# Four graph layers in one kernel: in the attention with heads of 32, TensorE makes a row ahead in mid-head and GpSimd its selection a whole head ahead

**Trace summary.** One profiled execution on the slowest core, in us unless ns is written; L12 is line 12 of the kernel. 1 busy time (PEld: TensorE's weight loads), 2 busy tenths in 40 slices (PEclk: granted clock), 3 DMA queues, 4 the chain that ended last, 5 costly groups with the idle time before them and its releaser, 6 DMA issues. The chain is left out here.

```text
span 1208.7 us, 19260 instructions
## 1 busy us (share of the span) xinstructions
PE 1035.1 (86%) x7446; PEld 803.1 (66%) x7446; DVE 713.2 (59%) x1125; ACT 450.3 (37%) x760; POOL 258.3 (21%) x190
## 2 busy tenths in 40 slices
PE   4899974999995879888999999999999967568883
PEld 3688731899994458646747668576785745368883
DVE  4373267889894545185225645355463536599964
ACT  4631045576753420242223323233332324444532
POOL 1000003587980000050000000000000020167870
PEclk9799986999997789978799999999999988779997
DMA  7000010000000000101200000000000000000001
GB/s 291 8 1 1 1 37 0 2 1 0 0 2 28 1 0 1 41 23 32 64 1 1 1 0 0 0 0 0 0 0 1 1 16 5 0 2 1 0 2 47
DMA packets 13771, 18.39 MB, mean 15 GB/s; under 512 B 3485, under 2 KB 11576, under 8 KB 13698
## 3 DMA queue, kind: packets, MB, share of 16 engines
q1 hardware_dynamic: 13426, 17.20, 4.2%
q10 hardware_dynamic: 272, 0.26, 0.1%
HBM read 16.07 MB, written 1.39 MB: 14 GB/s over the span
## 5 line engine op out<-in xcount | busy, mean ns | idle before, releaser
L1216 DVE SCALAR_TENSOR_TENSOR gat8h_neg<-gat8h_row,gat_hj,g_AT 128x586 f16<-128x586 f32 (+1 forms) x176 | 146.9, 914 | 20.1 <-PE gat8h_ag L1072 15.6
L1063 PE MATMUL gat8h_ag<-gat8h_vv,gat8h_neg 128*128 128x260 f16 x792 | 146.1, 276 | 10.3 <-ACT gat8h_vv L1164 10.3
L1065 PE MATMUL gat8h_ag<-gat8h_vv,g_AT 128*128 128x130 f16 x792 | 141.3, 221 | 0.0
L2041 PE MATMUL steps_sums<-g_AT,ggnns_nm 128*128 128x512 f16 (+1 forms) x660 | 129.0, 354 | 7.7 <-DVE ggnns_nm L2266 4.8
L2068 PE MATMUL steps_gate<-steps_uv,ggnns_gw 128*128 128x512 f32 (+1 forms) x540 | 125.8, 372 | 0.0
L1434 DVE SCALAR_TENSOR_TENSOR gat3h_neg<-gat3h_row,gat_hj,g_AT 128x1354 f16<-128x1354 f32 x72 | 111.2, 1619 | 8.1 <-ACT gat3h_copied L1395 7.7
L1307 PE MATMUL gat3h_ag<-gat3h_vv,gat3h_neg 128*128 128x132 f16 x968 | 95.1, 225 | 17.9 <-POOL gat3h_neg L1352 9.7
L2041 PEld LDWEIGHTS steps_sums<-g_AT,ggnns_nm 128*128 128x128 f16 x660 | 63.4, 98 | 70.6 <-DVE ggnns_nm L2266 5.9
L2068 PEld LDWEIGHTS steps_gate<-steps_uv,ggnns_gw 128*128 128x128 f32 x540 | 95.6, 189 | 16.4
L1307 PEld LDWEIGHTS gat3h_ag<-gat3h_vv,gat3h_neg 128*128 128x128 f16 x968 | 90.7, 100 | 22.2 <-POOL gat3h_neg L1352 10.7
L1726 POOL TENSOR_TENSOR g_x<-g_x,g_m2b 128x256 f32<-128x256 f32 x11 | 7.5, 713 | 422.0 <-issue 422.0
(11 more groups left out here) (366 smaller groups left out, 1899.8 us busy)
## 6 DMA issues: line engine op xcount, KB each, us to landing
cos_space<-in_adj_dram SPq DMA_DIRECT2D x6, 677.0 KB, 16.2
cos_early<-in_adj_dram SPq DMA_DIRECT2D x4, 677.0 KB, 11.7
out_dram<-g_x SPq DMA_DIRECT2D x5, 256.0 KB
g_x<-in_x_dram SPq DMA_DIRECT2D x2, 512.0 KB, 5.5
l_mw<-in_L_lin_dram SPq DMA_DIRECT2D x2, 512.0 KB, 4.1
gates_wst<-in_r_WT_dram SPq DMA_DIRECT2D x1, 768.0 KB
gates_wst<-in_z_WT_dram SPq DMA_DIRECT2D x1, 768.0 KB
gates_wst<-in_h_WT_dram SPq DMA_DIRECT2D x1, 768.0 KB
```

What stands on the lines that cost most here:

```text
L1063: pe.matmul(out[:, 0:4 * V1], neg[c][:, t, off:off + 128], vv[e][:, t, 0:4, :], start=t == 0, stop=False)
L1065: pe.matmul(out[:, 2 * V1:4 * V1], g.AT[:, t, i * 128:(i + 1) * 128], vv[e][:, t, 4:6, :], start=False, stop=False)
L1216: dve.scalar_tensor_tensor(out=neg[c][:, t, 0:valid[c]], in0=line(c), scalar=hj[:, t, bass.ds(h, 1)], in1=g.AT[:, t, starts[c]:starts[c] + ...
L2041: mm = pe.matmul(sums[number[("sum", c, m)] % 2][:, 0:w], nm[p][:, t, f * 128:(f + 1) * 128], adj[:, t, a:a + w], start=t + p == 0, stop=t ...
```

**Old kernel.**

| what | value |
|---|---|
| median of 3 runs | 1207.69 us (1206.09 to 1211.49) |
| profiled execution: time, span | 1210.49 us, 1208.7 us |
| mean granted TensorE clock | 0.918 |
| PE busy | 1035.1 us (86%) |
| DVE busy | 713.2 us (59%) |
| ACT busy | 450.3 us (37%) |
| POOL busy | 258.3 us (21%) |

**Computes.**

```python
h = jnp.maximum(_layernorm(x, axis=-1), 0.0)
...
H, D = (8, OUT_DIM // 8)
Wh = (x @ W.T).reshape(n, H, D)
s_src = jnp.einsum('jhd,d->jh', Wh, a_src)
s_dst = jnp.einsum('ihd,d->ih', Wh, a_dst)
e = jax.nn.leaky_relu(s_dst[:, None, :] + s_src[None, :, :], negative_slope=ALPHA)
e = jnp.where((adj > 0)[:, :, None], e, NEG)
attn = jax.nn.softmax(e, axis=1)
h_prime = jnp.einsum('ijh,jhd->ihd', attn, Wh).reshape(n, H * D)
...
```

**Change tried.** TensorE makes the rows of heads 0 and 1 before the first head, and then, after the second group of head h, the row of head h+2 (before: at the start of head h the row of h+1). ScalarE copies that row after the third group, behind the negation (before: at the start of a head). GpSimd makes the selections of heads 0 and 1 first of all; from then on each selection stands between the scaling of the values and their low half, a head earlier than before, when it stood ahead of the masks.

```diff
--- before.py
+++ after.py
@@ -1281,15 +1281,14 @@
                     mm = pe.matmul(row[e][:, q, 0:w], sel[e][:, :], b.row[:, a:a + w], start=True, stop=True)
                 mm.then_inc(row_mm, 1)
 
-            pe.wait_ge(sel_ok, 1)
-            for q, (a, w) in enumerate(CHV):
-                mm = pe.matmul(row[0][:, q, 0:w], sel[0][:, :], b.row[:, a:a + w], start=True, stop=True)
-            mm.then_inc(row_mm, 1)
+            for e in range(2):
+                pe.wait_ge(sel_ok, e + 1)
+                for q, (a, w) in enumerate(CHV):
+                    mm = pe.matmul(row[e][:, q, 0:w], sel[e][:, :], b.row[:, a:a + w], start=True, stop=True)
+                mm.then_inc(row_mm, 1)
             pe.wait_ge(pad_ok, 4)
 
             def head(h, e, follow):
-                if follow:
-                    rows(h + 1, 1 - e)
                 pe.wait_ge(vneg_ok, h + 1)
                 for n, (a, k) in enumerate(groups):
 
@@ -1308,6 +1307,8 @@
                             mm = pe.matmul(out[:, 2 * V1:4 * V1], g.AT[:, t, off:off + 128], vv[e][:, t, 4:6, :],
                                            start=False, stop=t == NT - 1)
                     mm.then_inc(agg_mm, 1)
+                    if follow == 2 and n == 1:
+                        rows(h + 2, e)
 
             head_pairs(pe, H, head)
 
@@ -1335,12 +1336,14 @@
                 parts_of = [g.ident[0:32 + H, bass.ds(h + first, 1)].broadcast_to([32 + H, 128]) for first in (0, 32)]
                 pool.tensor_tensor(sel[e][0:32 + H, :], *parts_of, ALU.add).then_inc(sel_ok, 1)
 
-            def values(h, e):
+            def scaled(h):
 
                 pool.tensor_tensor(vf[:, :, :, :],
                                    val[:, :, bass.ds(h * V1, V1)].unsqueeze(2).broadcast_to([128, NT, 2, V1]),
                                    b.f[:, :, :, bass.ds(h, 1)].broadcast_to([128, NT, 2, V1]),
                                    ALU.mult).then_inc(vf_ok, 1)
+
+            def low(h, e):
                 pool.wait_ge(vhi_ok, h + 1)
                 pool.tensor_tensor(vv[e][:, :, 1:6:4, :], vf[:, :, :, :], vv[e][:, :, 0:5:4, :],
                                    ALU.subtract).then_inc(vlo_ok, 1)
@@ -1356,18 +1359,19 @@
                 pool.memset(sel[e][:, :].bitcast(F32), 0.0).then_inc(pad_ok, 1)
                 pool.wait_ge(pad_ok, e + 1)
             select(0, 0)
+            select(1, 1)
             for e in range(2):
                 pool.memset(neg[e][:, :, N:NP], 0.0).then_inc(pad_ok, 1)
-            values(0, 0)
-            select(1, 1)
+            scaled(0)
+            low(0, 0)
             masks(0, 0)
             hold(pool, vlo_ok, 1, passed)
-            values(1, 1)
+            scaled(1)
+            hold(pool, row_mm, 1, passed)
+            select(2, 0)
+            low(1, 1)
 
             def head(h, e, follow):
-                if follow == 2:
-                    hold(pool, row_mm, h + 1, passed)
-                    select(h + 2, e)
                 if follow:
                     masks(h + 1, 1 - e)
                     total(pool, h, e)
@@ -1375,7 +1379,10 @@
 
                     hold(pool, vlo_ok, h + 2, passed)
                     hold(pool, val_ok, h + 3, passed)
-                    values(h + 2, e)
+                    scaled(h + 2)
+                    hold(pool, row_mm, h + 2, passed)
+                    select(h + 3, 1 - e)
+                    low(h + 2, e)
 
             head_pairs(pool, H, head)
 
@@ -1405,11 +1412,11 @@
             compare(0, 0)
             high(0, 0)
             negate(0, 0)
+            copy_row(1, 1)
 
             def head(h, e, follow):
                 act.wait_ge(val_ok, h + 1)
                 if follow:
-                    copy_row(h + 1, 1 - e)
                     act.wait_ge(agg_mm, NG * (h + 1))
                     compare(h + 1, 1 - e)
                 for n, (a, k) in enumerate(groups):
@@ -1421,6 +1428,8 @@
                         high(h + 1, 1 - e)
                     if follow and n == 2:
                         negate(h + 1, 1 - e)
+                        if follow == 2:
+                            copy_row(h + 2, e)
 
             head_pairs(act, H, head)
```

**Forecast.** The prediction took VectorE's mask writes, 13.95 us a head, to bound the last attention stage. It took 1.3 us of VectorE's waits and 1.24 us of final lag, together 2.5 us, from 1207.69 us: 1205.2 us, range 1201.5 to 1209.0 us.

**Effect.** About level: a run takes 0.43% less time than it did.

The changed kernel took 1203.57 us (median of 20 runs, 1202.21 to 1206.92), the kernel before 1208.68 us (20 runs, 1205.93 to 1211.78). The ratio is 0.9957, with a 95% interval of 0.9949 to 0.9966: 4 to 6 us less.

What follows compares the result with a forecast made beforehand.

Steps and rivals of the forecast that it cites:

- within 0.5%: Whole kernel: time stays within 0.5% of the kernel before, chance 0.86; faster by more 0.08, slower by more 0.06.
- The expected gain of 2.5 us: Last attention stage: 1.3 us of VectorE's waiting back plus 1.24 us at the last head's end, together 2.5 us.
- The mask writes of VectorE set the pace: Last attention stage: VectorE's mask writes bound each head, which stays at 13.95 us because no mask write gets shorter.
- falls below VectorE, and the lag goes: Last stage: the chain through GpSimd, shorter by 0.39 us, drops below VectorE's 13.95 us; TensorE's final lag, 1.24 us, is won once.
- The waits of VectorE, 2.1 us: Seams between heads: VectorE waited 2.1 us in all for the row's copy; 1.3 us of that comes back.
- The way to the other side: TensorE stalls about 1 us for GpSimd's selection, the copy delays the last eviction; six heads start 0.8 us late, 1212 us.

**Why the prediction was right, and where it was not.**

The range forecast, 1201.5 to 1209.0 us around 1205.2 us, held the measured 1203.57 us, and "within 0.5%" came true (-0.43%). The expected gain of 2.5 us was half of what was measured by the medians, 5.1 us, and two thirds of the 3.74 us inside the stage of the two profiles. The engine that the sum was built on did not set the pace, so that the time came out this near is in part luck: the range was 7.5 us wide.

**The main cause.** A chain through TensorE, ScalarE and GpSimd paced the last attention stage: the end of a head's second group of matmuls, its eviction by ScalarE, the high half of the next head's values, their low half, the selection, two masks on GpSimd, and TensorE's tile of the next head that uses them. GpSimd's masks started every 14.03 us; with the selection (0.39 us) out of the chain they start every 13.68 us. With the selection moved alone the kernel took 1204.02 us (ratio to before 0.9966, 0.9953 to 0.9979), with the row and its copy moved alone 1208.24 us (1.0006, 0.9996 to 1.0015), and with 0.60 us of useless GpSimd work put into the changed kernel's chain 1209.79 us, with the masks 14.24 us apart.

**"The mask writes of VectorE set the pace" was the step that failed.** It was read from 27 masks in 41.85 us without a gap, 13.95 us a head. That row had waits in it, too short for the view to print: its second head starts 14.02 us after its first, the chain's distance, and the same 27 masks take 41.55 us in the changed kernel. VectorE's own time is 13.84 us a head (45 masks in 69.19 us), 0.2 us below the chain's 14.03 us. TensorE stood still for GpSimd's tile, 9.7 us in all, in seven heads. So a head did not stay at one length, as forecast: it went from 14.03 to 13.68 us. Even then VectorE did not set the pace. ScalarE evicted TensorE's second groups 13.66 to 13.69 us apart; VectorE, slower by 0.16 us a head, had begun with a lead, and only for the last two heads was it used up (TensorE's wait for GpSimd's tile shrank from 1.2 to 0.27 us over five heads and was gone). The Trainium skill (Perfetto Trace Analysis, Identifying the Most-Contended Engine) says to optimise the engine of highest occupancy first. In this stage, TensorE aside, that was VectorE, busy 111.19 of 125.82 us; yet 0.39 us a head taken out of the chain on GpSimd, busy 90.10 us, moved the stage. Here the measurement decides for the chain. The Trainium skill (Perfetto Trace Analysis, Optimization Strategy) has one find the gaps of an engine and the instruction that will raise the semaphore waited for. Done for TensorE, this trace bears it out: its gap of 1.24 us at the start of head 4 names GpSimd's mask.

**The chain, shorter by the selection, "falls below VectorE, and the lag goes": right, though it had been above VectorE by 0.2 us a head.** The chain's 13.68 us are below VectorE's 13.84 us. TensorE's wait for GpSimd fell from 9.7 to 3.2 us, and from VectorE's last mask to the last eviction it took 11.07 us instead of 12.10. The prediction booked 1.24 us for this lag, measured were 1.03 us.

**The waits of VectorE, 2.1 us, "of that I expect 1.3 us back": too little, and for another reason.** From its first mask to the end of its last VectorE took 113.72 us before and 111.01 us after, 2.71 us less; with the lag's 1.03 us these are the 3.74 us. Of the 2.1 us, 1.64 us stood behind one stretch in which TensorE's granted clock was 0.66; without the stretch the row at the seam costs VectorE one gap of 0.5 to 0.6 us, as the kernel with the selection alone shows. So moving the row and its copy (0.86 and 1.30 us) was worth 0.2 us of the stage at most: two profiles each gave 122.30 and 122.17 us without it, 122.08 and 122.28 us with it.

**The clock was left out.** The prediction has no term for it. It was worth 1.5 us of the 3.74: both profiles before have one stretch of low clock inside the stage, two of the changed kernel and two with the selection alone have none, and where a longer chain or the selection put back between the low half and the masks kept TensorE waiting for GpSimd (11.5 and 13.6 us) there were two and three. That the waits bring the clock down is what these eight profiles suggest, and is not shown; it fell at one seam between heads among several alike, and nothing in the rows foretold at which. The Trainium skill (TensorE: Matmul & The Clock Gate, Part 1) puts it as "the default state is throttled, and activity releases the throttle". The trace agrees: the granted clock was 0.50 while TensorE waited for the first masks and 1.00 once the heads ran.

**The way to the other side** (TensorE stalls for the selection in mid-head, the copy holds up the last eviction, 1212 us) was there and cost nothing that the stage shows: TensorE waits 0.50 us for the selection in five heads, 2.5 us in all, but while the chain through GpSimd runs beside it, and VectorE waited 0.27 us for the last eviction, once (0.5 us in a second profile).

**What stays open.** The medians differ by 5.1 us and the stage of the profiles by 3.74. The interval of the ratio reaches down to 4.1 us, so 0.4 us or more are without a place. More stretches of low clock in other executions of the kernel before would fit; neither of its two profiles shows more than one. With the selection moved alone the two measures agree better: 3.8 us by medians of the same rounds (1207.79 and 1204.02 us), 3.5 us in the stage.

**What to carry to other kernels.**

When two engines or two chains repeat in nearly the same time, measure the distance between the starts of the same instruction on each, head by head, before naming one the pace. A merged row without a gap can hide waits of 0.1 us in every round, and a chain that runs through several engines shows as the pace of none of them. A small operation (0.39 us here) inside a chain that repeats was worth nearly its full length in every round (0.36 us), while larger ones beside it (0.86 and 1.30 us) were worth 0.2 us at most in all.

**What the runs showed of the hardware.**

- A stretch of low clock (0.66 granted over 5 us, part of it at 1.2 GHz), in a stage that behind its first head runs at 2.4 GHz, cost 1.5 us of pace each time (15.57 us instead of 14.03 between two mask starts). It came at or just behind the seam between two heads, where TensorE waits, but at 7 of 28 such seams only in the four profiles that have any.
- GpSimd's tensor_tensor on 40 partitions took 0.39 us for 128 elements and 0.60 us for 256 by their rows, and made the distance of the masks longer by 0.36 and 0.56 us, so about 0.15 to 0.2 us of the small one don't go with the elements (an estimate from these two, of which the small one writes fp32r and the large one float32).
